# Idle TensorE products in an expert unit's prelude, and a new interleaving of the last stage

## What was changed

A helper issues products of the bf16 identity with four copies of itself (512 columns) into a PSUM bank that later rounds overwrite. For final_0 alone TensorE issues 4 of them before prelude step 1, 6 before step 2, 8 before step 3 (a step in which TensorE has no work of its own) and 8 before step 4: 26. A single wait stands before the first, for the bank's last reader in experts_1. The orders of all five queues in the last stage are also new.

```diff
@@ -153,6 +153,12 @@
 
     for _ in range(n):
         nc.tensor.matmul(bank(b, spare), b.mean_w[:], b.mean_w[:].unsqueeze(1).broadcast_to([128, 4, 128]), start=True, stop=True)
+
+
+def idle_products(nc, b, spare, n):
+
+    for _ in range(n):
+        nc.tensor.matmul(spare, b.ident_bf[:], b.ident_bf[:].unsqueeze(1).broadcast_to([128, 4, 128]), start=True, stop=True)
 
 
 def bank(b, i, n=1):
@@ -447,6 +453,7 @@
 
     PRELUDE = 5
     LAG = 2
+    IDLE = {1: 4, 2: 6, 3: 8, 4: 8}
     PER_ROUND = 2
     ROUNDS = PAIRS // PER_ROUND
     STEPS = VECTOR_STEPS = PRELUDE + ROUNDS + LAG + 2
@@ -468,7 +475,7 @@
 
     def __init__(self, nc, b, sem, carve, seq, weight_rows, ups, sum_bank, after, earlier=None, beside_scan=False):
         self.nc, self.b, self.weight_rows, self.sum_bank, self.beside_scan = nc, b, weight_rows, sum_bank, beside_scan
-        self.after, self.before, self.banks_free = after, None, None
+        self.after, self.before, self.banks_free, self.fills_holes = after, None, None, False
         self.x = b.x[:, seq * SEQ:(seq + 1) * SEQ]
         (self.affinity, self.negated, self.chain, self.routed, self.turned, self.copied, self.stored) = (
             sem(n) for n in ("affinity_ready", "affinity_exp", "routing_steps", "routing_ready", "weights_turned", "weights_copied", "weights_stored"))
@@ -501,6 +508,10 @@
             if self.banks_free:
                 pe.wait_ge(*self.banks_free)
                 pe.wait_ge(*self.weights_loaded)
+        if self.fills_holes and k in self.IDLE:
+            if k == min(self.IDLE):
+                pe.wait_ge(self.before.silu, self.ROUNDS + 1)
+            idle_products(nc, b, self.ups[1], self.IDLE[k])
         if k < 2:
             self.norm.tensor(pe, self.x, self.places, steps=(k,))
         elif k == 2:
@@ -946,6 +957,7 @@
         order = [units[n] for n in ("experts_0", "experts_1", "final_0", "final_1")]
         for before, after in zip(order, order[1:]):
             after.before = before
+        units["final_0"].fills_holes = True
 
     def steps(self, engine, begun):
 
@@ -1762,11 +1774,11 @@
 
 
 TAIL_ORDER = {
-    "tensor": "eEEeEEeEeEEeEEEEEeeEESSeSeeSSSSeeeSSSeeSSeeSeSeSSeeSeeeSsSssSSssSSsSSSsFFsFsFsFFsFssFssFsFssFFsFsssFsFssFsffFfFFfFfFFffffffFffffFfffffffff",
-    "scalar": "eEEeEEEeEeEeEEEEEeeSSeSeeSSSeSeSSeSeSeSeSeeSSeSeeSeSSsSsSssSsssFsFFFFssFssssFFssFsFsFsFssFsFFFffFffFFFfFFfffffffffffffffff",
-    "vector": "fsESeEeEeEEeEEFEeEEEEEEEeeSSeSeeSSSeSSeSeSSSeSSeSSeSSeSSeSSeSSeSeSSeeeSeSSSsSssSSSSSsSsSsssFsFFsFssssFssssssFssFssFssFssFssFssssFsssFsFsFffFFffFFFFfffFFfffffffffffFffffff",
-    "gpsimd": "EffSSfSefessfssssEEFsFFFFSESEeSeSeEEEEEEeeeeeeSeeSSeeSeSeSSeeSeeSSSSSSSSsssssFssFsFsFsFsFssFsFssFFFFFFFFffffffffffffffff",
-    "sync": "effeEfSfSSSSsssssEEFFEEEeeEEeeeeFSeSSSeeSeeeeSSFeeSSeSSsFssssssFsssFFsFFFFFFFFFFffffffffffffffOo",
+    "tensor": "eEEeEEeEEEeeEEEEEeeEESSeSSeeSSSeSeeSSeeSSeeSeSeSeeSSeeeSsSsSSssSSsSsSsSsFFFFssFFsFsssFsFsFsFsFssFsFssFssFsffFffFFfFFFfFfFfffffffffffffffff",
+    "scalar": "eEEeEEEeEeEEEEEeEeeSSeSeeSSSeSSeSeSeeSSeeSeSeSeSeSSeSsSsSSsssssFsFssFFFFssFsFssFsFssFssFsFsFFFffFffFFFfFFfffffffffffffffff",
+    "vector": "eEESeEeEfEeEEEEEseEFEEEEeSSeeSeeSSSeSSeSeSSSeSSeSSeSSeSSeSSeSSeSeSSeeeSeSSSSsSsSsSSSsSsSsssFsFFsFssssssFssssFssFssFssFssFssssFssFsssFsFsFffFfFFfFFFfffffFFfffffffFffffffff",
+    "gpsimd": "eEeEeFFEEeeFSSffffESSSSSFEEsssssssEEEEeeeeeFeSeeSSeeSeSeSeSeSeeSfSSSSSSSsssssFssFsFFsFssFssFsFssFFFFFFFFffffffffffffffff",
+    "sync": "EEeEeFFFSSSEeESffffEESesssssEeeeeeFSeSeeSeSeSSeeSSSeeSSssssssFFFsssFFssFFFFFFFFFffffffffffffffOo",
 }
 
 

```

## What the kernel has to compute

```python
def experts(x, ...):                       # 64 experts, top 8 per token
    aff = xf @ centroids.T
    _, idx = top_k(aff + expert_biases, 8)
    w = sigmoid(take(aff, idx)); w = w / (w.sum() + 1e-8)
    cw = zeros((T, 64)).at[rows, idx].add(w)
    h = silu(einsum('td,edf->etf', xf, W_up))
    y = einsum('etf,efd->etd', h, W_down)
    return silu(xf @ Ws_up) @ Ws_down + einsum('etd,te->td', y, cw)

x = x + 0.5 * experts(layernorm(x))        # units experts_0, experts_1
x = x + state_space(layernorm(x))          # units scan_0, scan_1: 16 states, a scan over 256 tokens
x = x + 0.5 * experts(layernorm(x))        # units final_0, final_1
```

## The kernel as it stood

| | |
|---|---|
| time, median of 3 runs | 577.31 us (577.07 to 577.91) |
| the profiled execution's own time | 577.96 us |
| its span on the slowest core (core 3) | 576.0 us |
| spans of the 8 cores | 565.2 to 576.0 us |
| mean granted TensorE clock of the cores | 0.954 (core 3) to 0.975 of full speed |
| busy share of core 3: TensorE, VectorE, ScalarE, GpSimd | 86%, 62%, 60%, 40% |
| chain that ended last, after 360 us: L536, L528, L872, L729 | 15.8%, 13.2%, 6.6%, 5.7% |

### Profiler output for the unedited kernel

How to read it: one execution, slowest core, us unless ns; L and a number is a source line. 1 busy time by engine, 2 the same in 40 slices (tenths; PEclk the granted TensorE clock), 3 DMA queues, 4 the chain that set the end, 5 groups by cost and what they waited for, 6 DMA issues and landing times. The chain is left out here.

```text
span 576.0 us, 8078 instructions; the slowest of 8 cores (565.2 to 576.0 us)
## 1 busy us (share of the span) xinstructions
PE 494.8 (86%) x2560; PEld 333.9 (58%) x2560; DVE 355.0 (62%) x982; ACT 343.0 (60%) x789; POOL 229.4 (40%) x216
## 2 busy tenths in 40 slices
PE   5788898998899999788879777899699865998897
PEld 1275765766555676445545555666467432666585
DVE  0635556666243556866757665373699898996444
ACT  1357865897677556496858785444574734644222
POOL 0248525383000000655354631234259622894443
PEclk7779999999999999999999999899889985899999
DMA  7750000000034452070000003345175020632553
GB/s 174 239 183 1 1 1 1 2 1 2 24 100 131 139 166 82 20 292 1 1 1 1 1 2 78 73 111 114 39 166 127 36 74 6 156 101 73 121 140 92
DMA packets 32026, 44.24 MB, mean 77 GB/s; under 512 B 3120, under 2 KB 28688, under 8 KB 31728
## 3 DMA queue, kind: packets, MB, share of 16 engines
q1 hardware_dynamic: 31408, 42.78, 26.8%
q10 hardware_dynamic: 576, 0.95, 0.7%
HBM read 37.92 MB, written 5.80 MB: 76 GB/s over the span
## 5 line engine op out<-in xcount | busy, mean ns | idle before, releaser
L572 POOL TENSOR_TENSOR work<-work 128x512 f32<-128x512 f32 x54 | 68.1, 1268 | 86.5 <-DVE work L634 57.0
L1380 POOL TENSOR_TENSOR work<-work 128x512 f32<-128x512 f32 x32 | 40.7, 1271 | 103.9 <-DVE work L1343 103.9
L556 ACT ACTIVATE work<-psum 128x512 f32<-128x512 f32 (+1 forms) x68 | 39.2, 582 | 65.1 <-PE psum L528 60.5
L528 PE MATMUL psum<-work,w_up 128*128 128x256 f32 x256 | 70.0, 399 | 3.6 <-DVE work L634 2.5
L536 PE MATMUL psum<-work,w_down 128*128 128x256 f32 x256 | 68.6, 393 | 4.2 <-POOL work L572 4.2
L1538 POOL TENSOR_TENSOR work<-work 128x384 f32<-128x384 f32 (+1 forms) x48 | 42.9, 898 | 71.3 <-DVE work L1531 71.0
L634 DVE SCALAR_TENSOR_TENSOR work<-work,psum 128x512 f32<-128x512 f32 (+1 forms) x68 | 44.8, 667 | 30.2 <-ACT work L556 29.8
L528 PEld LDWEIGHTS psum<-work,w_up 128*128 128x128 f32 x256 | 49.8, 199 | 20.2 <-issue 7.7
L536 PEld LDWEIGHTS psum<-work,w_down 128*128 128x128 f32 x256 | 48.4, 194 | 16.5 <-POOL work L572 8.5
L1300 PE MATMUL psum<-wqkv,xn 128*128 128x512 f32 x96 | 51.0, 633 | 7.4 <-DVE work L1343 5.9
L1501 DVE CUSTOM_DVE_ANT_0 work<-psum,mask 128x192 f32<-128x192 f32 (+1 forms) x128 | 34.2, 319 | 28.8 <-PE psum L1401 20.4
(11 more groups left out here) (203 smaller groups left out, 996.9 us busy)
## 6 DMA issues: line engine op xcount, KB each, us to landing
work<-expert_weight_rows SPq DMA_DIRECT2D x64, 256.0 KB, 4.2
position_scores<-w_up SPq DMA_DIRECT2D x16, 320.0 KB, 2.3
work<-position_scores SPq DMA_DIRECT2D x32, 128.0 KB, 2.9
w_up<-in_up_weights SPq DMA_DIRECT2D x1, 2048.0 KB, 8.4
w_down<-in_down_weights SPq DMA_DIRECT2D x1, 2048.0 KB, 13.4
mix<-in_mix_weights SPq DMA_DIRECT2D x2, 789.0 KB, 10.5
qk<-state_readout_rows SPq DMA_DIRECT2D x2, 512.0 KB, 5.1
spare<-state_readout_rows SPq DMA_DIRECT2D x2, 512.0 KB, 5.5
```

The source lines that it names most:

```text
L528: ins = nc.tensor.matmul(up[:, n * SEQ:(n + 1) * SEQ], b.w_up[:, pair * 128:(pair + 1) * 128], self.xn, start=True, stop=True)
L556: nc.scalar.activation(part(self.tanh_h[p % self.TURNS]), part(self.ups[p % self.TURNS]), ACT.Tanh, scale=0.5).then_inc(self.tanh, 1)
L572: return queue.tensor_tensor(h, h, self.weights[load % 2][:, p % self.PER_LOAD], ALU.mult)
L1380: pool.tensor_tensor(rotated, rotated, crossed, ALU.add).then_inc(added, 1)
```

## A guess before measuring

It took TensorE's late half-speed work, paid for near scan_1's end, as the bound, with VectorE the other limit through the scans; 577.3 - 2.5 = 574.8 us, range 571.5 to 578.0.

## Measured

Change in run time: -0.69%.

The changed kernel takes 575.11 us (median of 20 runs) beside 577.77 us for the kernel before on the same chips (20 runs). The ratio of the two kernels is 0.9931, 95% interval 0.9909 to 0.9954; a second set gave 0.9952 (0.9927 to 0.9978). It is faster by 0.5 to 0.7%, about 3 to 4 us. The medians also hold executions in which the cores of one die were disturbed, up to 622 us, and the ratios and the means further down leave those out.

The account below looks back on a forecast made before the run.

Parts of the forecast that it names:

- some 4 us of TensorE work: Beside scan_1's start: TensorE work saved by 493 us if the clock rises early, with 11.1 us free for idle products.
- That the clock rises, and in time: final_0's prelude beside scan_1's start: near-continuous TensorE work from 474 us on should raise the clock by about 480 us.
- That the idle products fit into the holes: final_0's prelude: 26 products, at most 10.1 us at full clock, stand mostly in holes; 11.1 us free if clock rises early.
- the bound of 10.1 us: final_0's prelude: the most the 26 idle products take at full clock, bounded by 0.39 us for a pair of 256 columns.
- The way to the slower side: Before final_0's transposition: clock rises too late, 16 products take 10.1 us in about 4 us; ends 3 us later; slower 0.16.
- That 2 to 3 us of it reach the end: End of scan_1: it ends, and final_1 begins, 2 to 3 us earlier, and nearly all of that reaches the kernel's end.
- a TensorE backlog that has to be paid off: Near scan_1's end: TensorE work done late at half speed is paid for there, before final_1 can begin.
- That the new orders bring nothing, within 1 us: Last stage: final_0's first gating one state later on VectorE, its last rounds earlier; counted as nothing, within about 1 us.

## Afterwards

### Why the prediction was right in sum and wrong in its terms

The prediction put the kernel at 574.8 us, by one term: 26 idle products hold TensorE's clock up beside the start of scan_1, that takes some 4 us of TensorE work away by 493 us, and 2 to 3 us of it reach the end. The new orders were counted as nothing, within about 1 us. The kernel took 575.11 us, with a ratio of 0.9931 to the kernel before. The sum held by luck: two terms were off in opposite directions.

- **That the clock rises, and in time: right.** In the kernel before TensorE was granted 0.50 of its clock (1.2 GHz) in the 16 us of final_0's prelude, being idle for 6.25 of them. On the changed kernel's slowest core it was granted 0.82 and then 1.00, and final_0's first up products took 1.13 us in place of 2.07 us. The first ten idle products still ran at the half level, the last sixteen at the full one. With the new orders but without the idle products the clock was at 0.50 again from 474 to 482 us. The Trainium skill ("TensorE: Matmul & The Clock Gate", section "HAM oscillation — how this bites in real kernels") describes such a pattern: waits between groups of products bring the clock down, and the next group starts cold. The trace of the kernel before agrees, with 6.25 us of waits and 0.50 granted.
- **That the idle products fit into the holes: right on most cores.** They occupied 8.45 us, under the bound of 10.1 us. With the idle products alone, final_0's routing weights were copied 10.6 to 11.1 us after scan_1's start, against 11.4 us before, so the transposition was not held up. In the whole change it was 10.6 to 11.9 us, and the core with 11.9 us was the slowest of its profile, on which scan_1 gained nothing (49.04 us). The way to the slower side, in which the clock rises too late and the kernel ends 3 us later, did not happen.
- **That 2 to 3 us of it reach the end: mis-sized, about twice too large.** With the idle products alone in the old orders the ratio was 0.9977, about 1.3 us, and scan_1 took 47.83 us in the mean against 49.06. All of it was won before final_0's second gating; after that scan_1 took 26.3 us as before (26.2). The step that failed was to read a TensorE backlog that has to be paid off from a TensorE that is busy for 13.66 of 14 us and stands on the chain at the end. VectorE has hardly more room (13.31 of 14 us): it repeats one gating (0.68 us) and one state (0.70 us for its drive, 1.22 us for its scan) every 2.52 us, with hardly any idle time between them, and scan_1 ended 6.38 us after VectorE began its last state on all eight cores, before and with the idle products alone. So TensorE work done earlier only waits: with the idle products alone TensorE was idle for 2.4 us of the 8 us from 482 us on, waiting for VectorE, and VectorE for 0.5 us. The 4 us of TensorE work that the prediction counts as saved had shrunk to 0.2 us by final_0's first down products, which began 20.6 us after scan_1's start in place of 20.9. TensorE was full from there on too (14.00 of 14 us), so which of the two engines would gain by being faster there is not shown.
- **That the new orders bring nothing, within 1 us: wrong, and by the middle of the intervals this is the larger part of the gain.** The new orders alone gave 0.9960, and the mean of the eight cores' spans fell by 2.3 us; their early half alone, up to scan_1, gave 0.9965, about 2.0 us. The prediction looked only at the places where the idle products stand, and gave no reason for putting the orders at nothing. The late half of the orders, the only one it names, does two things. Without idle products it makes scan_1 0.6 us longer (49.64 us for 49.06). With them, leaving it out gave 0.9971 against 0.9952, which the intervals of the slowest core don't tell apart, but the mean of the eight spans fell by 1.6 us without it and by 3.1 us with it. It puts final_0's first gating about 2 us later (17.0 to 18.3 us after scan_1's start for 14.9 to 16.2), which costs scan_1 nothing beside the idle products.
- **Main cause of the measured outcome.** Two parts that add up: the new orders, 0.9960 by themselves, and the idle products, 0.9977 by themselves. Their product is 0.9937, and the whole change measured 0.9931 and 0.9952; in the mean of the eight spans it is 2.3 and 1.1 us, and 3.1 us for the whole. The early half of the orders and the idle products do not make up the gain by themselves: together they measured 0.9971, 1.6 us in the mean of the spans, no clear gain over either of them alone.
- **What is shown and what is open about the early half.** Shown: the way from experts_0's end to scan_0 is shorter by 0.9 us in the mean and scan_0 by 0.7 us (1.0 us over all profiles), and scan_0's eight projections ran at the full clock (1.97 us) on 40 of 40 timelines of cores with the new order, where before six cores of eight took 2.90 to 3.60 us. The shorter way goes with the clock and not with the order as such: on the two cores of the kernel before that kept it, the way was 19.8 us, shorter than the 20.2 us of most cores with the new order. Eight idle products in front of those projections, with everything else as before, brought 1.99 us on every core, shortened the way by 1.3 us, and the mean of the eight spans fell by 1.1 us (0.5 to 1.7). Yet the ratio of the slowest core's time was 0.9998 (0.9980 to 1.0016), so that the clock there makes the kernel faster by its metric is not shown. The shorter scan_0 does not come from the clock of those projections, as the eight idle products left it at 52.84 us; what shortens it was not isolated, nor which of the moves keeps the clock up.
- **Where some of it is lost again.** DMA's share of the chain on the slowest core went from 1% to 6% (one profile each). It goes mainly with the orders: with the new orders alone it was 7%, with their early half alone 5%, and with the idle products alone 3%. With the early half of the orders and the idle products together, one core's final_0 waited 2.87 us for its first routing weights and its scan_1 took 51.2 us. How often this happens, and what it costs the slowest core, was not measured.

### What to carry to other kernels

Filling TensorE's waits with idle products before a short chain of real ones was worth 1.3 us here for 8.45 us of idle products: what that chain gained at double clock, and not the TensorE work saved after it, as another engine was as full there. Look for an engine with a constant period before booking a saving on the one that looks full. When a change moves the order of the work as well, test the parts by themselves and together: the part of a diff farthest from its headline can carry most of the time, and two parts need not add up. And a shorter stage on every core can show in the mean of the cores (1.1 us here) and not in the slowest core's time, which is the metric.

### What the runs showed of the hardware

- The same eight products took 1.97 us on some cores and 2.90 to 3.60 us on others of one execution, with 1.9 us of idle TensorE ahead of them in both cases. The granted clock did not fall in the hole but behind it: on the six slow cores of the kernel before it went from 1.00 to 0.50 between 0.2 and 0.9 us after the eight had begun, while they ran back to back, and on the two others only 6.6 and 6.8 us after. With 8 idle products in the hole none of the eight cores was slow. Two windows of core 6, whose eight begin at 404.94 us, show it (PEclk is the third number from the end):

```profile
404.94:405.70 0.76, 0.76 (x4) 0.68 (x5) 0.51 (x1) 0.76 (x1) 0.70 (x1) 1.00 0.00 0
406.00:409.00 3.00, 3.00 (x8) 1.54 (x7) 0.88 (x2) 0.23 (x2) 1.48 (x2) 0.50 0.00 0
```

- A stage fixed by VectorE repeated within 0.03 us on 24 timelines of cores of three kernels (49.05 to 49.08 us), though the whole kernel's time scatters by several us. Differences far below the scatter of the total can be read from such a stage.
